# Last gathers of a graph network: the one-hot compare reads its row of numbers from PSUM, and the spare product behind each step is left out

## What was changed

The numbers 0 to 127 are copied once into a PSUM bank, and the compare of this stage reads them from there instead of from `iota_row` in SBUF. The bank was the one that the spare products wrote; these are left out.

```diff
-def push(pe, k, spare):
-
-    ones = k.ones.bitcast(BF16)
-    pe.matmul(spare, ones[:, 0:1], ones[:, 0:1], start=True, stop=True)
...
-        spare = psum(nc, ctx, "l3_spare", [1, BANK])
-        s_zeros, s_hot, s_sum, s_taken, s_free, s_lasts, s_here, s_used = sems(nc, k, *(f"l3_{n}" for n in (
-            "zeros", "hot", "sum", "taken", "free", "lasts", "here", "used")))
+        numbers = psum(nc, ctx, "l3_numbers", [P, 512])[:, 0:P]
+        s_zeros, s_hot, s_sum, s_taken, s_free, s_lasts, s_here, s_used, s_number = sems(nc, k, *(f"l3_{n}" for n in (
+            "zeros", "hot", "sum", "taken", "free", "lasts", "here", "used", "number")))
...
                 pe.matmul(sums[:, bank_of(node[u] + turn, D)], onehot[:, u % HALF, :], flat[:, bass.ds(at, D)],
                           start=False, stop=True, skip_group_check=True).then_inc(s_sum, 1)
-                push(pe, k, spare[:, 0:1])
                 fold_beside(t)
...
-                compare(dve, k, onehot[:, t % HALF:t % HALF + QUAD, :], None, node).then_inc(s_hot, QUAD)
+                rows = numbers.unsqueeze(1).to_broadcast([P, QUAD, P])
+                compare(dve, k, onehot[:, t % HALF:t % HALF + QUAD, :], rows, node).then_inc(s_hot, QUAD)
 
             dve.memset(zeros[:, :], 0.0).then_inc(s_zeros, 1)
+            dve.tensor_copy(numbers, k.iota_row[:, :]).then_inc(s_number, 1)
+            dve.wait_ge(s_number, 1)
             hot(0)
```

## What the kernel has to compute

```python
def _srgnn_conv(x, W, b, src, dst, num_nodes):
    xl = x @ W.T + b
    msgs = xl[src]
    agg = jax.ops.segment_sum(msgs, dst, num_segments=num_nodes)
    cnt = jax.ops.segment_sum(jnp.ones((src.shape[0],), x.dtype), dst, num_segments=num_nodes)
    return agg / jnp.maximum(cnt, 1.0)[:, None]
...
input_in = _srgnn_conv(hidden, W_in, b_in, src, dst, n)
input_out = _srgnn_conv(hidden, W_out, b_out, dst, src, n)
inputs = jnp.concatenate([input_in, input_out], axis=-1)
gi = inputs @ W_ih.T + b_ih
gh = hidden @ W_hh.T + b_hh
```

## Baseline

| what | value |
|---|---|
| median of 3 runs (lowest to highest) | 6630.23 us (6623.2 to 6631.11) |
| the profiled execution, its span | 6642.56 us, 6640.8 us |
| busy over the span: PE, DVE, ACT, POOL | 5292.8, 3131.7, 596.3, 4764.0 us |
| step products of the last gathers, first and last start | 4242.1, 6438.5 us |
| gathers of the last gathers, first and last start | 4234.9, 6424.2 us |
| gathers: first turn, second turn, mean of one | 962 ns (x832), 986 ns (x880) |
| granted clock, 4700 to 4900 us (first turn) | 0.61 |
| granted clock, 5700 to 5900 us (second turn) | 0.91 |
| granted clock, 6300 to 6430 us (second turn, gate work done) | 0.60 |
| one step at 5057.44 us: pair of products, then the spare one; next step starts | 1.22 us, 0.16 us; 5058.69 us |

### One profiled run, no edit

One profiled execution on the slowest core, in us unless ns is written; L12 is line 12 of the kernel. 1 busy time (PEld: TensorE's weight loads), 2 busy tenths in 40 slices (PEclk: granted clock), 3 DMA queues, 4 the chain that ended last, 5 costly groups with the idle time before them and its releaser, 6 DMA issues. The chain is left out here.

```text
span 6640.8 us, 81561 instructions
## 1 busy us (share of the span) xinstructions
PE 5292.8 (80%) x17807; PEld 3004.2 (45%) x17807; DVE 3131.7 (47%) x6860; ACT 596.3 (9%) x1592; POOL 4764.0 (72%) x4778
## 2 busy tenths in 40 slices
PE   6777887669777777556677887799999999899987
PEld 3444443545333333245454477444444444444443
DVE  2223554568777777765564266511111133333327
ACT  0000000452000000010000001300000000000014
POOL 5777776768777777777777343777777777777765
PEclk8777887989777767678887599765665699999969
DMA  5444444333999999757776187433333344444456
GB/s 151 153 152 150 151 153 160 116 103 127 314 316 315 315 315 315 220 184 250 249 245 196 43 242 202 137 104 104 104 105 105 106 133 134 134 134 134 133 115 194
DMA packets 693161, 1164.20 MB, mean 175 GB/s; under 512 B 104128, under 2 KB 490285, under 8 KB 692614
## 3 DMA queue, kind: packets, MB, share of 16 engines
q0 software_dynamic: 224288, 633.55, 31.6%
q1 hardware_dynamic: 468344, 525.21, 24.5%
q10 hardware_dynamic: 110, 0.23, 0.0%
HBM read 870.83 MB, written 287.77 MB: 174 GB/s over the span
## 5 line engine op out<-in xcount | busy, mean ns | idle before, releaser
L2192 PE MATMUL l_sums<-big 128*128 (+1 forms) x3520 | 1588.6, 543 | 182.3 <-DMA big<-x_rows,place_tab 103.3
L195 DVE TENSOR_TENSOR big<-iota_row,dst_tab 128x512 f32<-128x512 f32 x660 | 458.6, 695 | 1618.6 <-PE l_sums L2192 853.7
L1280 POOL DMA_INDIRECT bin_rows<-staging,place_tab x832 | 1008.2, 1212 | 280.0 <-issue 245.0
L2149 POOL DMA_INDIRECT big<-x_rows,place_tab x880 | 867.7, 986 | 268.2 <-issue 245.1
L1166 POOL DMA_INDIRECT big<-kv_rows,idx_tab x880 | 833.1, 947 | 283.2 <-issue 227.5
L578 POOL DMA_INDIRECT big<-in_x,big x832 | 834.5, 1003 | 269.7 <-issue 245.7
L2149 POOL DMA_INDIRECT big<-x_rows,idx_tab x832 | 800.3, 962 | 261.9 <-issue 249.6
L1220 PE MATMUL es_q<-big 128*128 x1760 | 754.1, 559 | 197.4 <-DVE big L1239 193.5
L2192 PEld LDWEIGHTS l_sums<-big 128*128 128x128 f32 x3520 | 719.3, 243 | 342.2 <-issue 311.6
L612 PE MATMUL l_sums<-big 128*128 x1760 | 703.9, 526 | 212.2 <-SPq L137 157.1
L1603 PE MATMUL ws_sums<-big 128*128 128x264 f32 x1760 | 496.9, 440 | 213.8 <-DVE big L1624 205.2
(11 more groups left out here) (299 smaller groups left out, 5288.0 us busy)
## 6 DMA issues: line engine op xcount, KB each, us to landing
v_edge<-big SPq DMA_DIRECT2D x880, 128.0 KB, 4.2
big<-v_edge SPq DMA_DIRECT2D x220, 512.0 KB
bin_rows<-big SPq DMA_DIRECT2D x110, 520.0 KB
sims<-bin_rows SPq DMA_DIRECT2D x110, 520.0 KB, 4.3
staging<-in_edges SPq DMA_DIRECT2D x104, 520.0 KB
gate_rows<-big SPq DMA_DIRECT2D x49, 512.0 KB
big<-gate_rows SPq DMA_DIRECT2D x49, 512.0 KB, 3.4
big<-kv_rows,idx_tab POOLq DMA_INDIRECT x880, 4.7
```

Source lines behind the costliest of these rows:

```text
L195: return dve.tensor_tensor(out, rows, columns.unsqueeze(2).to_broadcast([P, QUAD, P]), ALU.is_equal)
L1280: pool.indirect_dma_start(k.bin_rows, bass.IndirectOffsetOnAxis(ap=k.place[:, c:c + 1], axis=0), k.staging[:, g % 2, j, :], None).then_inc ...
L2149: pool.indirect_dma_start(ring[:, u, :], None, k.x3_rows, bass.IndirectOffsetOnAxis(ap=column, axis=0)).then_inc(s_row[u], 16)
L2192: pe.matmul(sums[:, bank_of(node[u] + turn, D)], onehot[:, u % HALF, :], flat[:, bass.ds(at, D)], start=False, stop=True, skip_group_check ...
```

## Timing with the edit

The edit hardly moved the run time (-0.45%).

With the change the kernel takes 6595.43 us (median of 8 runs, 6586.72 to 6608.12); the kernel before, run beside it, takes 6626.79 us (6620.24 to 6631.11). The ratio is 0.9955, 95% interval 0.9944 to 0.9966: 31 us faster, or 22 to 37 us by the interval.

What follows compares the result with a forecast made beforehand. The prediction took GpSimd's gathers to set the pace of the last stage. It summed 10 + 16 + 1 = 27 us, less about 3 for waits, to 24 us on 6630: 6606 us, 6588 to 6640 in 8 cases of 10.

Steps and rivals of the forecast that it cites:

- Gathers on GpSimd set the pace: Last gathers, 4235 to 6438 us: starts are 1.25 us apart, and GpSimd waited for TensorE only 23.2 us in all.
- The deduction of 3 us: Last gathers: about 3 us of the summed 27 us gain would turn into waits for data, leaving 24 us.
- First turn, 10 of the 12 us over the median: First turn's 832 gathers: nearly all of their 12 us over the median is the compares', about 10 us gained.
- Second turn, 16 us: Second turn's 880 gathers: of 33 us over the median about 16 go; the gate work's scalar_tensor_tensor stays.
- TensorE's backlog behind the last gather, 1 us: Behind the last gather: without spare products TensorE's 14 us backlog may shrink by 1 or 2 us; 1 counted.
- The way to the other side, up to 6665 us: Second turn: without spare products TensorE's clock may fall from 0.91 towards 0.60, waits growing by 60 us; chance of slower 0.12.

## Afterwards

### Why the prediction was right, and where its sizes were off

**The main cause.** The kernel is faster because a compare with both operands in SBUF holds up a gather that begins during it, and a compare with one operand in PSUM doesn't. GpSimd sets the pace of the last gathers, so each such delay went into the time. In the kernel before 225 of 1712 gathers began inside a compare and 142 of them were held (they took over 0.975 us where a free one takes 0.945), 34.8 us too much in all; with the change 177 began inside one, and the surplus was 0.8 us. With the PSUM compare alone and the spare product kept, the ratio to before is 0.995 (0.9936 to 0.9963), with the spare product alone left out 0.9991 (0.9982 to 1.0), with both 0.9955 (0.9944 to 0.9966). With each compare from SBUF made twice the kernel is 60 us slower than with one; with each from PSUM made twice it isn't slower than with one (0.9944 of before, and 0.9955).

The Trainium skill, "SBUF — State Buffer", section "Who interferes with whom", says that a VectorE instruction with two SBUF inputs contends with a GpSimd instruction that reads SBUF, and that one with at most one SBUF input (outside its two-port modes) does not. The traces agree: the gather takes its row numbers from a table in SBUF, and surpluses of up to 0.52 us are there in compares with both operands in SBUF and not in those with one in PSUM.

**Gathers on GpSimd set the pace: right.** The prediction read this from 1.25 us between gathers and only 23.2 us of waits for TensorE. The distance from first to last gather fell by 38.3 us, with gathers shorter by 37 us in sum; the waits for TensorE stayed (20.7 us). The deduction of 3 us for gains that would turn into waits for data was not needed. TensorE did wait longer for gathered rows (161.9 us after 103.3 us), but it isn't the engine that sets the pace.

**First turn, 10 of the 12 us over the median: right in kind, low in size.** The mean gather fell from 962 to 946 ns, 13 us.

**Second turn, 16 us: the term that was mis-sized.** The prediction halved the surplus of 33 us between the compares and the gate work's scalar_tensor_tensor, as it took both to be about as long (152 us of compares and 121 us of the other in that turn). It measured 24 us (986 to 959 ns). How long an operation runs is not what counts, but how often a gather begins in it and how far from its end: in the kernel before 128 gathers of this turn began in compares and 121 in scalar_tensor_tensor, but 87 of the first and only 55 of the second were held, 22.1 against 13.0 us. The gate work's part stayed but for 1.9 us: it was 11.1 us with the change. So some 22 of the 24 us are the compares'.

**TensorE's backlog behind the last gather, 1 us: missed.** Its last product began 14.3 us after the last gather, and now begins 14.5 us after it. The 14 us aren't TensorE's backlog: at that end most products wait for their rows, which land 13.2 us after the issue in the median of the last 10 gathers with the change (10.4 us in the last 13 before it), where it is 2.7 us in the middle of the second turn (2.9 before). So a step's cost hardly shows. The chain in the timeline of the kernel after, PE alone:

```profile
6377.24 1.22 PE L2186 MATMUL l_sums<-big 128*128 128x256 f32 x2 [0.40 <-DMA big<-x_rows,place_tab]
6379.09 1.22 PE L2186 MATMUL l_sums<-big 128*128 128x256 f32 x2 [0.63 <-DMA big<-x_rows,place_tab]
```

**The sum.** 24 us were forecast and 31 measured. The trace gives 38, one execution against one, just above the interval's 22 to 37 us; and the profiled execution of the kernel before took 6642.56 us, more than any of its 8 runs (up to 6631.11 us); the rest of that difference isn't resolved. By the same distance from first to last gather the PSUM compare alone is worth 31.6 us and the spare products alone 6.3 us. The prediction gave the spare products 1 us, at the end. What the traces show instead is that fewer gathers began in a compare without them (176 and 177, after 225 and 217 with them), which matters only while the compares hold gathers. The median gather was also 2 to 3 ns shorter without them, but with each compare from SBUF made twice and no spare product it was 949 ns again. That the spare products' effect on the time isn't zero is not shown (0.9982 to 1.0).

**The way to the other side, up to 6665 us: its condition came only in small part, and it cost nothing.** It was that without spare products the clock of the second turn falls from 0.91 towards 0.60 and TensorE falls behind. The windows of the kernel before (busy us and count for PE, PEld, DVE, ACT and POOL, then granted clock, DMA share, GB/s):

```profile
4500.00:5200.00 700.00, 651.47 (x1756) 305.91 (x1755) 101.14 (x146) 24.01 (x64) 531.18 (x555) 0.61 0.36 105
5500.00:6200.00 700.00, 634.44 (x2310) 344.05 (x2309) 251.92 (x407) 23.26 (x62) 535.12 (x542) 0.92 0.44 134
```

and those of the kernel after:

```profile
4500.00:5200.00 700.00, 522.05 (x1181) 254.77 (x1182) 102.20 (x148) 23.92 (x64) 529.40 (x561) 0.73 0.36 106
5500.00:6200.00 700.00, 561.39 (x1801) 361.28 (x1800) 257.04 (x417) 23.92 (x64) 531.25 (x555) 0.87 0.45 137
```

In the second turn the clock fell from 0.92 to 0.87, and GpSimd still made 555 gathers where it had made 542. In the first turn it rose. GpSimd's waits for TensorE were 20.7 us in all, after 23.2, so neither change of the clock put it behind.

### What to carry to other kernels

Where gathers by indirect DMA set the pace, compare their mean with their median: a mean well above the median means some long ones, and the timeline tells in which VectorE operation those began. If both tensor operands of that operation lie in SBUF, moving one of them to PSUM (a constant above all, copied once) takes the delay away at no cost to VectorE, here 693 and 690 ns. Only a constant row was moved here, for 0.45% of the kernel's time; the gate work's operations still cost 11.1 us. What can be gained is bounded by the surplus of the gathers that begin in that operation, and must be counted from the timeline and not split by busy time.

### What the runs showed of the hardware that wasn't expected

**A held gather goes on when the compare ends, to some hundredths of a microsecond.** Of the 225 gathers of the kernel before, sorted by how much of the compare was left when they began (surplus: the gather's time over 0.945 us):

| left of the compare, us (mean) | gathers | mean surplus, us |
|---|---|---|
| 0.06 | 46 | 0.00 |
| 0.14 | 36 | 0.02 |
| 0.25 | 25 | 0.13 |
| 0.34 | 58 | 0.21 |
| 0.46 | 11 | 0.34 |
| 0.53 | 29 | 0.41 |
| 0.63 | 5 | 0.51 |
| 0.72 | 15 | 0.00 |

The surplus is what is left less 0.12 us; that fits a read of SBUF some 0.12 us into the gather (estimated from this table). The last row are gathers that began within some 0.04 us of the compare's start: those weren't held. Nor were gathers that a compare met in the middle. In the kernel with two compares from SBUF in a row, the 26 gathers that began with 0.87 us left, close to the end of the first compare, also went free (0.005 us on the mean): they seem to slip in between the two.

**In the other direction the delay is short.** A compare that begins just ahead of a gather is itself the longer one (kernel before):

```profile
6291.90 0.76 DVE L195 TENSOR_TENSOR big<-iota_row,bin_tab 128x512 f32<-128x512 f32 x1 [4.58 <-PE l_sums L2192]
6291.94 0.95 POOL L2149 DMA_INDIRECT big<-x_rows,place_tab  x1 [0.31 <-issue]
```

Of the 438 compares from SBUF between the first gather and the last, 19 took over 0.70 us and up to 0.76; all of these began between 0.04 us before and 0.02 us after a gather's start, and the gather beside them wasn't held. No compare from PSUM took over 0.70 us, in three kernels. It fits a short read of the gather that holds the compare when it comes first; that is argued from these times, not shown by itself.

**A third kind of operation holds gathers.** Two gathers of the kernel after that began at the very end of a PSUM compare took 1.07 and 1.08 us. In both a tensor_scalar from SBUF to SBUF, with its scalar in SBUF too (0.34 us long), began 0.08 us before the gather. In the kernel with PSUM compares and spare products 16 gathers began in this operation and 15 were held, 1.8 us in all; the 3 that began where it overlaps a compare were held as well. Copies from PSUM held none, nor did the gate work's own tensor_tensor with one operand in PSUM, in which 57 gathers of the kernel before began.

**TensorE's granted clock in the first turn rose when work was taken away:** 0.61 before, 0.73 after, 0.68 with the spare product alone left out, 0.64 with the PSUM compare alone. In the second turn the same four are 0.92, 0.87, 0.85 and 0.93. The Trainium skill, "TensorE: Matmul & The Clock Gate", Part 1, says that activity releases the throttle; the second turn agrees, the first goes the other way. It is the spare products that go with it: leaving them out raised the first turn's clock with either compare (0.61 to 0.68, 0.64 to 0.73) and lowered the second's. Why the first turn rises is open.
